# Adapter matmuls on one row half of the array per tile, with one copy of the folded rows

### What does this kernel compute?

```python
# cond: base product plus the tile's rank-16 adapter
c = x @ W + (x @ A[idx]) @ B[idx]                    # 512 -> 512
# ffn: base, plus 8 experts of rank 16, the top 2 by a gate
base   = c @ W_base.T + b_base
logits = c @ W_gate.T                                # 8 columns
route  = top2_softmax(logits)
h      = c @ A_ffn.T                                 # 8 * 16 = 128 columns
out    = x + base + (h * route) @ B_ffn
```

### Which lines change?

Each adapter matmul reads only its own tile's 50 rows of `xa_t` and `bw_rows` (partitions 0 to 49 or 64 to 113) in place of 114. `bw_rows` becomes one copy instead of two. The memset of a whole copy on VectorE is narrowed to the middle 136 columns of the one copy, and the memset on GpSimd goes, with the waits on both. The number of matmuls, their columns and their order stay; so do the DMAs.

```diff
--- before.py
+++ after.py
@@ -83,7 +83,7 @@
         cs_lo = sb("cs_lo", [P, 3, 2, HALF], F32R)
         bw_hi = sb("bw_hi", [P, WIDE], F32R)
         bw_lo = sb("bw_lo", [P, WIDE], F32R)
-        bw_rows = sb("bw_rows", [P, 2, PAIRS, WIDE], F32R)
+        bw_rows = sb("bw_rows", [P, PAIRS, WIDE], F32R)
 
         xa_rows = sb("xa_rows", [P, 2, P])
         xa_t = sb("xa_t", [P, 2, P], F32R)
@@ -161,7 +161,7 @@
         cl_summed, cl_plus_i, cl_hi_done, cl_lo_done = sem("cl_summed"), sem("cl_plus_i"), sem("cl_hi_done"), sem("cl_lo_done")
         cr_summed, cr_plus_i, cr_hi_done, cr_lo_done = sem("cr_summed"), sem("cr_plus_i"), sem("cr_hi_done"), sem("cr_lo_done")
         bw_summed, bw_hi_done, bw_lo_done = sem("bw_summed"), sem("bw_hi_done"), sem("bw_lo_done")
-        even_zeros, odd_zeros = sem("even_zeros"), sem("odd_zeros")
+        bias_rows_zeroed = sem("bias_rows_zeroed")
         bw_loaded = [sem(f"bw_loaded{q}") for q in range(PAIRS)]
         bias_rows_loaded = sem("bias_rows_loaded")
         la_hi_done, la_lo_done = sem("la_hi_done"), sem("la_lo_done")
@@ -195,6 +195,10 @@
         def raw_la(t):
             return lora_raw[:, t, 0:KC * R].rearrange("p (c r) -> p c r", c=KC)
 
+        def lora_rows(t):
+
+            return slice(t % 2 * Q, t % 2 * Q + ROWS)
+
         def own_cols(t):
             return slice(0, OWN) if t % 2 == 0 else slice(R, R + OWN)
 
@@ -283,17 +287,16 @@
 
             def spread(part, n, q, loaded):
                 for h in range(2):
-                    sp.dma_start(bw_rows[h * Q + n * R:h * Q + (n + 1) * R, h, q, :].bitcast(F32),
+                    sp.dma_start(bw_rows[h * Q + n * R:h * Q + (n + 1) * R, q, :].bitcast(F32),
                                  part[h * Q + q * R:h * Q + (q + 1) * R, :].bitcast(F32)).then_inc(loaded, DMA)
 
-            sp.wait_ge(even_zeros, 1)
-            sp.wait_ge(odd_zeros, 1)
+            sp.wait_ge(bias_rows_zeroed, 1)
             sp.wait_ge(bias_lo_done, 1)
             for h in range(2):
                 for n, part_of_bias in enumerate((bias_hi, bias_lo)):
                     row = h * Q + ONES + n
                     for cols, of in ((slice(0, HALF), slice(HALF, D)), (slice(HALF + GH, WIDE), slice(0, HALF))):
-                        sp.dma_start(bw_rows[row:row + 1, h, :, cols].bitcast(F32),
+                        sp.dma_start(bw_rows[row:row + 1, :, cols].bitcast(F32),
                                      part_of_bias[:, of].bitcast(F32).unsqueeze(1).broadcast_to([1, PAIRS, HALF])
                                      ).then_inc(bias_rows_loaded, DMA)
             sp.wait_ge(cl_hi_done, KC)
@@ -338,10 +341,6 @@
             pool.wait_ge(const_ready, 2)
             for h in range(2):
                 nc.gpsimd.memset(xa_rows[:, :, h * Q + ONES:h * Q + ROWS], 1.0).then_inc(const_ready, 1)
-            pool.wait_ge(const_ready, 4)
-            nc.gpsimd.memset(bw_rows[:, 1].bitcast(F32), 0.0).then_inc(odd_zeros, 1)
-            pool.wait_ge(odd_zeros, 1)
-            pool.wait_ge(even_zeros, 1)
 
             def split_la(t):
                 if t >= 2:
@@ -590,7 +589,7 @@
             act.dma_start(out[NT - 1, :, 0:HALF], y_out[:, NT - 1, 0:HALF]).then_inc(out_stored, DMA)
 
         def vector_program(dve):
-            nc.vector.memset(bw_rows[:, 0].bitcast(F32), 0.0).then_inc(even_zeros, 1)
+            nc.vector.memset(bw_rows[:, :, HALF:HALF + GH].bitcast(F32), 0.0).then_inc(bias_rows_zeroed, 1)
 
             def lo(out, raw, hi, done):
                 nc.vector.tensor_tensor(out, raw, hi.bitcast(F32), ALU.subtract).then_inc(done, 1)
@@ -921,8 +920,6 @@
             def Lora_left(q):
                 pe.wait_ge(xa_t_done, q + 1)
                 if q == 0:
-                    pe.wait_ge(even_zeros, 1)
-                    pe.wait_ge(odd_zeros, 1)
                     pe.wait_ge(bias_rows_loaded, 8 * DMA)
                 pe.wait_ge(bw_loaded[q], 6 * DMA)
                 if q in SEVEN:
@@ -930,14 +927,14 @@
                     pe.wait_ge(z_done, SEVEN.index(q) + 1)
                 for t in (2 * q, 2 * q + 1):
                     cols = slice(0, LEFT) if seven_a(t) else slice(HALF, WIDE)
-                    mm = nc.tensor.matmul(left(t)[:, LORA_LEFT], xa_t[0:COLS, q % 2, :], bw_rows[0:COLS, t % 2, q, cols],
+                    mm = nc.tensor.matmul(left(t)[:, LORA_LEFT], xa_t[lora_rows(t), q % 2, :], bw_rows[lora_rows(t), q, cols],
                                           start=False, stop=False, skip_group_check=True)
                 mm.then_inc(lg_done, 1)
 
             def Lora_right(q, tiles):
                 for t in tiles:
                     cols = slice(HALF + GH, WIDE) if seven_a(t) else slice(0, HALF)
-                    mm = nc.tensor.matmul(right(t), xa_t[0:COLS, q % 2, :], bw_rows[0:COLS, t % 2, q, cols],
+                    mm = nc.tensor.matmul(right(t), xa_t[lora_rows(t), q % 2, :], bw_rows[lora_rows(t), q, cols],
                                           start=False, stop=False, skip_group_check=True)
                 mm.then_inc(lz_done, 1)
```

### What does the profiler show before the change?

The page is one execution under the profiler, slowest core; times in us unless marked ns, Lnnn a source line. Parts: engine busy times, 40 slices in busy tenths (PEclk is TensorE's granted clock), DMA queues, the critical chain, the costliest instruction groups (busy, mean ns, idle before and its releaser), DMA issues.

```text
span 62.9 us, 1315 instructions
## 1 busy us (share of the span) xinstructions
PE 59.1 (94%) x406; PEld 57.8 (92%) x406; DVE 47.5 (76%) x138; ACT 36.0 (57%) x91; POOL 23.8 (38%) x46
## 2 busy tenths in 40 slices
PE   4979999999999999999999999999999999999950
PEld 4969999999999999999999899979999999999930
DVE  0958399985898989999768748887966695988530
ACT  1741799927499659075355378958167554177420
POOL 1000999799500897898009990000000000000400
PEclk9999999999999999999999999999999999999999
DMA  0799999802998006232323231381003500004436
GB/s 0 199 338 334 380 384 409 303 10 30 330 326 313 23 5 195 61 69 63 69 63 73 59 70 30 63 299 51 0 0 139 194 10 0 0 0 167 167 128 206
DMA packets 5528, 8.74 MB, mean 139 GB/s; under 512 B 1009, under 2 KB 2065, under 8 KB 5522
## 3 DMA queue, kind: packets, MB, share of 16 engines
q1 hardware_dynamic: 4978, 7.88, 39.6%
q0 software_dynamic: 256, 0.52, 2.3%
q10 hardware_dynamic: 288, 0.27, 1.3%
HBM read 5.26 MB, written 2.10 MB: 117 GB/s over the span
## 4 chain that ended last, share of the span: by engine, by line
PE 86%; DMA 5%; issue 2%; ACT 2%; DVE 1%
PE bank L807 21%; PE bank L809 20%; PE bank L808 20%; PE bank L815 8%; PE bank L817 6%; DMA w_raw<-fold_in 5%; PE bank L981 2%; PE bank L933 2%; PE bank L950 2%; PE bank L940 2%; PE bank L985 1%; ACT cs_hi L481 1%; PE bank L919 1%; ACT w_raw L514 1%; PE bank L992 1%
## 5 line engine op out<-in xcount | busy, mean ns | idle before, releaser
L807 PE MATMUL bank<-c_hi,x_hi 128*128 128x408 f32 (+1 forms) x40 | 13.5, 339 | 0.0
L809 PE MATMUL bank<-c_hi,x_lo 128*128 128x408 f32 (+1 forms) x40 | 13.4, 335 | 0.0
L808 PE MATMUL bank<-c_lo,x_hi 128*128 128x408 f32 (+1 forms) x40 | 13.4, 334 | 0.0
L395 POOL TENSOR_TENSOR x_raw<-x_raw 128x256 f32<-128x256 f32 x1 | 0.7, 738 | 20.7 <-DVE x_raw L702 20.7
L807 PEld LDWEIGHTS bank<-c_hi,x_hi 128*128 128x128 f32 x40 | 7.5, 188 | 0.1
L808 PEld LDWEIGHTS bank<-c_lo,x_hi 128*128 128x128 f32 x40 | 7.5, 188 | 0.0
L809 PEld LDWEIGHTS bank<-c_hi,x_lo 128*128 128x128 f32 x40 | 7.5, 188 | 0.0
L596 DVE TENSOR_TENSOR x_lo<-x_raw,x_hi 128x512 fp32r<-128x512 f32 (+1 forms) x10 | 7.5, 772 | 0.0
L503 ACT ACTIVATE top_prob<-top_val 128x1 f32<-128x1 f32 x16 | 3.8, 288 | 5.8 <-DVE top_val L735 5.7
L328 POOL DMA_DIRECT2D lora_raw<-lora x8 | 4.4, 556 | 5.8 <-issue 5.6
L807 PE MATMUL bank<-ffn_b_hi,hw_hi 128*128 128x256 f32 x16 | 4.8, 298 | 0.0
(11 more groups left out here) (137 smaller groups left out, 185.9 us busy)
## 6 DMA issues: line engine op xcount, KB each, us to landing
x_raw<-x_t SPq DMA_DIRECT2D x8, 256.0 KB, 4.4
out<-w_raw SPq DMA_DIRECT2D x7, 256.0 KB, 2.0
w_raw<-fold_in SPq DMA_DIRECT2D x4, 256.0 KB, 5.3
w_raw<-fold_in SPq DMA_DIRECT2D x3, 324.0 KB, 5.4
bw_rows<-bw_hi SPq DMA_DIRECT2D x16, 40.5 KB, 2.1
lora_raw<-lora POOLq DMA_DIRECT2D x8, 64.0 KB, 4.0
bw_rows<-bw_lo SPq DMA_DIRECT2D x8, 40.5 KB, 2.1
ffn_b_raw<-ffn_b SPq DMA_DIRECT2D x1, 256.0 KB, 6.5
```

The source lines that it names most:

```text
L807: nc.tensor.matmul(out, a_hi, b_hi, start=first, stop=False, skip_group_check=True)
L808: nc.tensor.matmul(out, a_hi, b_lo, start=False, stop=False, skip_group_check=True)
L809: return nc.tensor.matmul(out, a_lo, b_hi, start=False, stop=last, skip_group_check=True)
```

### How long did it take before?

| | before |
|---|---|
| time, median of 3 runs | 64.45 us |
| time of the profiled execution | 64.05 us |
| span of that execution in the trace | 62.9 us |
| TensorE matmuls busy (PE) | 59.1 us, 94% |
| VectorE / ScalarE / GpSimd busy | 47.5 / 36.0 / 23.8 us |
| share of PE in the chain that ended last | 86% |
| mean granted TensorE clock | 0.998 |

### What happened to the run time?

New time over old: 1.0148, so slower.

The changed kernel takes 65.44 us (median of 10 runs, 64.96 to 66.19) against 64.47 us before (median of 10, 63.85 to 64.97). The ratio is 1.0148, with a 95% interval of 1.010 to 1.0195: slower by 1.0 us.

What follows compares the result with a forecast made beforehand. TensorE was taken to bound the kernel. Slots saved by pairs sum to 1.08 us; less some 0.12 us at a wait and 0.1 to 0.2 us for the last tiles, about 0.8 us remain: 63.7 us, range 63.1 to 64.5.

Steps and rivals of the forecast that it cites:

- Matmuls on the two halves run side by side: Adapter matmul pairs on TensorE: disjoint rows and different banks let both run at once; seven pairs, 1.08 us in all.
- So that a pair takes one slot: Lora_left and Lora_right pairs on TensorE: each saves one slot, 4 x 0.18 + 3 x 0.12 = 1.08 us.
- stand apart and gain nothing: The two Lora_right matmuls of the last pair of tiles: not side by side, so no gain was counted.
- The strongest way to the other side: Adapter matmuls: no overlap, preload hindered, 0.06 us for each of 16, 1.0 us, 65.4 us; chance of slower 0.10.
- What was taken off the gain: TensorE's 1.08 us: some 0.12 us lost at the T2 at 35.25 us, 0.1 to 0.2 us for the last tiles.
- The memsets give nothing: 2.26 us on GpSimd and 2.2 us on VectorE lie in stages where TensorE never waits for them: no gain.

### Why was the prediction wrong?

The forecast was 63.7 us, in a range of 63.1 to 64.5; the kernel took 65.44 us against 64.47 before, slower by 1.0 us, where a gain of about 0.8 was expected.

**Matmuls on the two halves run side by side: right, with its size.** The prediction gave each of seven pairs one slot back (the slot is the distance from a matmul's start to the next one's), 0.18 us for 392 columns and 0.12 us for 256, 1.08 us in all. With both matmuls of every pair moved onto the same rows 0 to 49, which leaves the odd tiles' adapter part out of the output, TensorE took 1.08 us longer than in the changed kernel. The Trainium skill, "TensorE: Matmul & The Clock Gate", section "Measured speedup vs the span model", puts a pack of small matmuls at the duration of one plus about 4 ns for each further one. By that, the trace agrees: a pair with 256 columns takes 0.28 us together, as long as a single full-array matmul with 256 columns.

**"So that a pair takes one slot": this step failed, and it is the main cause of the outcome.** A slot of 0.18 or 0.12 us is the price of a matmul whose weights were loaded behind the one ahead of it. The prediction's sum put nothing down for the weight loads. At the border between full-array (114 or 128 rows) and half-array (50 rows) matmuls the load is not taken ahead: in the trace of the changed kernel it starts together with its matmul (at 30.49 us on the way in, at 30.98 us on the way out), while a load within full-array work starts with the matmul in front of its own (30.17 for the matmul at 30.28 us). A stretch of half-row matmuls pays for this on the way in (the matmul ahead 0.21 us instead of 0.12, the first in it 0.10 us more) and on the way out (0.09 us on the last in it, 0.10 us on the full-array one behind it): 0.39 us. The kernel has six such stretches, 2.3 us, against 1.08 us won back. Laid side by side, the two traces differ by 1.19 us over the six, and by 0.99 us in the end, as a wait that was there before has taken its part; the medians differ by 1.0 us. With the two copies, the zeros and the memsets kept and the row slices alone changed, TensorE took 1.02 us more than before.

The same page of the Trainium skill, section "The mechanism", states that a weight load is pulled ahead of running matmuls when it targets a row group that does not conflict or the background weight buffer, and then that a load overlaps with running matmuls only when the row groups differ. By that, the trace agrees for two halves: the two loads of a pair share a row of 0.18 us, as long as one. It differs from the "only": full-array loads were hidden behind full-array matmuls all along (slots of 0.12 us), and so was a load behind a matmul on the same half (a slot of 0.18 us with 392 columns); the measurement decides. Not hidden were those whose rows only partly coincide with those of the matmul running. At each of these borders the height of the matmuls changes too, between 50 rows and 114 or 128; no run separates the two, nor shows why the matmul in front takes 0.09 us longer.

**The two matmuls of the last pair of tiles "stand apart and gain nothing": they lose most.** Each of these two stands alone between full-array matmuls. With half rows in these two alone TensorE lost some 0.7 us at them, two thirds of the whole loss. They were counted as zero because there was nothing for them to overlap with; what counts is that each is a stretch by itself, 0.33 and 0.39 us in the changed kernel.

**The strongest way to the other side named the right time, 65.4 us, by a sum that was wrong in two terms.** It held that the matmuls don't overlap and that changes between full and half rows hinder the preload of weights, at 0.06 us for each of 16 matmuls; a time slower by over 0.5% had a chance of 0.10. The hindered preload is what happened. But there was overlap, worth 1.08 us, and the price goes by border, about 0.19 us for each of twelve: the two errors cancel, so that the agreement of the time is luck. With the last two half-row matmuls issued together, the same 16 matmuls in five stretches, TensorE took 0.48 us less than in the changed kernel, and the kernel 64.91 us.

**What was taken off the gain: one term seen rightly, one not shown.** The prediction took off 0.12 us because TensorE waited near 35 us for the routing's result already; that wait swallowed 0.16 us of the loss in its place. The 0.1 to 0.2 us more for the last tiles rested on no row, and no run shows them: outside the six stretches and the time from 35 to 37 us the delay moved by 0.03 us at most.

**The memsets give nothing: right.** GpSimd and VectorE lost 2.6 and 1.5 us of work; the kernels with and without them take the same stretch of TensorE within 0.03 us.

### What carries over to other kernels?

Using half of the array's rows pays by the pair and costs by the border: count the stretches, not the matmuls, and price a stretch at about 0.4 us where the stream otherwise hides its weight loads and a slot is 0.12 to 0.19 us. One or two pairs between full-array matmuls lost here (0.21 us with one pair, 0.09 us with two); by these numbers three pairs with 392 columns and no full-array matmul among them would win 3 x 0.18 - 0.39 = 0.15 us, an estimate that was not run. A single small matmul in a full-array stream is better left at full rows, zeros included: with 114 rows it took a slot of 0.12 us, like its neighbours with 128.

### What did the runs show of the hardware that was not expected?

The first matmuls of the kernel (fp32, weights straight from w_raw) differ from run to run. These are the first four in the kernel before and in the changed one:

```profile
3.97 1.00 PE L981 MATMUL bank<-w_raw 128*128 128x136 f32 x4 [0.35 <-DMA w_raw<-fold_in]
```

```profile
3.91 1.27 PE L978 MATMUL bank<-w_raw 128*128 128x136 f32 x4 [0.29 <-DMA w_raw<-fold_in]
```

The starts of the first eight lie up to 0.23 us apart at first (the very first distance is 0.22 to 0.39 us) and 0.12 us from some point on. That point comes 0.6 us behind the first start in the kernel before and 1.7 us behind it in the changed one, while the granted clock of that window reads 1.00 in both. This moved T1(0), the transpose from which TensorE's time above is counted, between 27.95 and 28.87 us over eight profiles, without relation to the row slices (the kernel with both tiles on one half had 28.16, the changed one 28.87). What sets it was not tried. It is as large as the effect that was to be measured, which is why the stretches are compared from T1(0).
